# Turned strips in two PSUM banks, first distances in the units' banks, and nine idle matmuls, in a ConvNeXt block with a graph block behind it

**Trace summary.** The page is one execution under the profiler, slowest core; times in us unless marked ns, Lnnn a source line. Parts: engine busy times, 40 slices in busy tenths (PEclk is TensorE's granted clock), DMA queues, the critical chain, the costliest instruction groups (busy, mean ns, idle before and its releaser), DMA issues.

```text
span 212.3 us, 6349 instructions; the slowest of 8 cores (205.4 to 212.3 us)
## 1 busy us (share of the span) xinstructions
PE 184.1 (87%) x2514; PEld 102.6 (48%) x2514; DVE 149.0 (70%) x460; ACT 117.5 (55%) x218; POOL 49.7 (23%) x49
## 2 busy tenths in 40 slices
PE   1389759979999999999998997999999999699761
PEld 1389334435435536556554654645564545344321
DVE  0328853443241619999988979999899898898773
ACT  2003554665145256876577685667866657466560
POOL 8207700058003002343230323233023300000000
PEclk9999975797555579999999999999999999999998
DMA  7899300000034033343334534444454335443411
GB/s 210 237 327 327 130 0 3 0 2 3 2 100 103 10 90 79 76 106 81 86 92 103 144 103 103 103 107 99 105 147 102 103 103 136 110 130 89 116 55 43
DMA packets 13070, 21.58 MB, mean 102 GB/s; under 512 B 7728, under 2 KB 8752, under 8 KB 12784
## 3 DMA queue, kind: packets, MB, share of 16 engines
q1 hardware_dynamic: 13040, 21.17, 36.8%
HBM read 19.36 MB, written 1.81 MB: 100 GB/s over the span
## 4 chain that ended last, share of the span: by engine, by line
PE 46%; DMA 28%; DVE 16%; issue 5%; ACT 2%; SPq 2%; DVEq 0%; ACTq 0%
DMA idxb<-idx_d 14%; DMA idx_d<-idx 9%; PE bank L949 7%; PE bank L935 6%; PE bank L756 5%; DMA cw<-in_conv 5%; DVE idx L640 4%; PE bank L745 4%; PE bank L862 4%; PE bank L790 3%; DVE t L633 3%; PE bank L736 3%; PE bank L726 2%; PE bank L894 2%; PE bank L814 2%
## 5 line engine op out<-in xcount | busy, mean ns | idle before, releaser
L949 PE MATMUL bank<-hot,pb 64*64 64x512 bf16 x588 | 43.0, 380 | 0.7 <-PE bank L935 0.4
L341 POOL TENSOR_TENSOR rn<-nv,mhalf 112x16 f32<-112x16 f32 x7 | 21.4, 3056 | 60.7 <-DVE hsq L599 60.7
L658 DVE TENSOR_REDUCE cw<-cv 112x128 f32<-112x1152 f32 (+1 forms) x26 | 32.5, 1293 | 0.8 <-ACT cv L478 0.8
L478 ACT ACTIVATE cv<-bank 112x1024 f32<-112x1024 f32 (+1 forms) x26 | 25.8, 993 | 10.7 <-PE bank L949 9.7
L658 DVE TENSOR_REDUCE cw<-ge 112x128 f32<-112x1152 f32 x24 | 31.1, 1337 | 0.0
L935 PE MATMUL bank<-yb,wo 32*64 32x512 f32 x392 | 28.7, 631 | 2.0 <-ACT ge L478 1.0
L478 ACT ACTIVATE ge<-bank 112x1024 f32<-112x1024 f32 x24 | 24.5, 1026 | 9.1 <-PE bank L949 8.0
L633 DVE MAX8 t<-bank 128x8 f32<-128x64 f32 x98 | 15.3, 217 | 13.7 <-PE bank L862 13.3
L649 DVE TENSOR_SCALAR hot<-idxb,par 128x2048 bf16<-128x2048 uint16 (+1 forms) x25 | 18.7, 751 | 8.9 <-DMA idxb<-idx_d 8.4
L405 ACT ACTIVATE gl<-bank,b1s 96x512 f32<-96x512 f32 (+1 forms) x28 | 15.7, 626 | 13.3 <-PE bank L745 13.3
L949 PEld LDWEIGHTS bank<-hot,pb 64*64 64x64 bf16 x588 | 17.8, 105 | 8.0 <-issue 2.1
(11 more groups left out here) (98 smaller groups left out, 255.8 us busy)
## 6 DMA issues: line engine op xcount, KB each, us to landing
idxb<-idx_d SPq DMA_DIRECT2D x49, 256.0 KB, 4.1
xr<-in_xres SPq DMA_DIRECT2D x1, 1568.0 KB, 19.1
out<-x SPq DMA_DIRECT2D x7, 224.0 KB, 4.0
cw<-in_conv SPq DMA_DIRECT2D x4, 352.0 KB, 8.8
cw<-in_conv SPq DMA_DIRECT2D x1, 1408.0 KB, 9.8
cw<-in_conv SPq DMA_DIRECT2D x2, 704.0 KB, 12.1
par<-in_params SPq DMA_DIRECT2D x1, 473.0 KB, 15.8
idx_d<-idx SPq DMA_DIRECT2D x24, 8.0 KB, 3.2
```

The source lines that it names most:

```text
L341: nc.gpsimd.tensor_tensor(rn[:, :], nv[:, :], mhalf[0:KP, :], ALU.pow).then_inc(s["rn_done"], 1)
L478: nc.scalar.activation(ge[n % 2][0:GR, q, 0:V * NN, 0:NB], bank[0:GR, EB + 2 * q:EB + 2 * q + V, :].rearrange("p v (i k) -> p (v i) k", k=NB),
L658: nc.vector.tensor_reduce(og[0:GR, q, 2 * n:2 * n + V, :].rearrange("p w i -> p (w i)"), ge[n % 2][0:GR, q, 0:V * NN, :], AX, ALU.max).the ...
L949: last = mm(bank[half:half + NN, EB + 2 * q + v, :], pb[rows, n % NPB, part, q, i, :], hot[rows, n % 2, i, :, q, :], start=False, stop=par ...
```

**Timings so far.**

| what | value |
|---|---|
| spans of the eight cores | 205.4 to 212.3 us |
| TensorE busy, core 5 | 184.1 us, 87% of the span |
| VectorE, ScalarE, GpSimd busy, core 5 | 149.0, 117.5, 49.7 us |
| chain of waits that ended last, core 5 | PE 46%, DMA 28%, DVE 16% |

**Reference program.**

```python
# x: (32, 24, 56, 56); both blocks keep the shape
def L0(x):                                        # ConvNeXt block
    h = depthwise_conv7x7(x, conv_w) + conv_b
    h = layernorm_over_channels(h, eps=1e-5) * ln_g + ln_b
    h = gelu(h @ w1 + b1)                         # 24 -> 96
    h = (h @ w2 + b2) * layer_scale               # 96 -> 24
    return h + x

def L1(x):                                        # graph block
    y = (conv1x1(x, fc1_w) + fc1_b) * fc1_s + fc1_t
    nodes = windows(y, 8)                         # 49 windows of 64 nodes per image, 24 channels
    xn = nodes / norm(nodes)
    dist = |xn_i|^2 - 2 xn_i . xn_j + |xn_j|^2
    idx = top_k(-dist, 9)                         # each node's 9 nearest, itself among them
    feat = concat(x_i, x_j - x_i)                 # for each of the 9
    h = max_k gelu((feat @ ew + eb) * es + et)    # 24 + 24 -> 48
    return (conv1x1(h, fc2_w) + fc2_b) * fc2_s + fc2_t + x

out = L1(L0(x))
```

**Change tried.**

- Turned strips alternate between banks 0 and 1, so turn m waits for the copy of turn m - 2 in place of that of turn m - 1. Turn 1 is issued right behind turn 0, ahead of the first expansion; before, it came behind it.
- The distances of units 0 to 2 are formed as those of the other units, in banks 0 and 1 with no break between the halves. The first waits until all turns have been copied out. They move from rounds 4, 5 and 6 (last point) to the points (5, 0), (5, 1) and (6, 1).
- The woven steps from the first norm turn on move one point later; the last, the second residual of unit 1, falls behind the last contraction, ahead of the units.
- The idle products become nine (2, 2 and 5), write to bank 3 (`EXP_BANK[0]`), and begin when five of the seven convolution groups have left PSUM (before: six, in bank 2, from the third group on). The small product that centres `w1` moves to bank 2.

```diff
-NWARM = 6
-T_BANK = 0
-EARLY_D = 1
+T_BANK = (0, 1)
...
-MLP_AT = {(1, 1): ("fc1", 0), (2, 1): ("norm", 0), (3, 0): ("fc1", 1), (3, 1): ("turn", 0), (4, 0): ("norm", 1),
-          (4, 1): ("project", 0), (5, 0): ("resa", 0), (5, 1): ("resb", 0), (6, 0): ("turn", 1), (6, 1): ("project", 1),
-          (7, 0): ("resa", 1), (7, 1): ("resb", 1)}
-MLP_SPREAD_AT = {(3, 1): 0, (6, 0): 1}
-MLP_DIST_AT = {4: 0, 5: 1, 6: 2}
+MLP_AT = {(1, 1): ("fc1", 0), (2, 1): ("norm", 0), (3, 0): ("fc1", 1), (4, 0): ("turn", 0), (4, 1): ("norm", 1),
+          (5, 0): ("project", 0), (5, 1): ("resa", 0), (6, 0): ("resb", 0), (6, 1): ("turn", 1), (7, 0): ("project", 1),
+          (7, 1): ("resa", 1), (8, 0): ("resb", 1)}
+MLP_SPREAD_AT = {(4, 0): 0, (6, 0): 1}
+MLP_DIST_AT = {(5, 0): 0, (5, 1): 1, (6, 1): 2}
...
         def dist_of(n, v, q):
-            if n < 3:
-                return bank[:, EARLY_D, NN * (2 * q + v):NN * (2 * q + v) + NN]
             return bank[:, D_BANK[q], NN * v:NN * v + NN]
...
             def turn(m):
                 pe.wait_ge(s["hn_done"], m + 1)
-                at_least(pe, s["hnt_done"], m)
+                at_least(pe, s["hnt_done"], m - 1)
                 for j in range(GROUPS // 4):
-                    last = nc.tensor.transpose(bank[:, T_BANK, 128 * j:128 * j + 128],
+                    last = nc.tensor.transpose(bank[:, T_BANK[m % 2], 128 * j:128 * j + 128],
...
                 at_least(pe, s["idx_done"], 4 * n)
+                if n == 0:
+                    pe.wait_ge(s["hnt_done"], NSTRIP)
                 for i in range(2):
                     r = slice(NN * i, NN * i + NN)
-                    if n < 3:
-                        mm(bank[r, EARLY_D, 0:4 * NN], identb[r, r], negb[r].rearrange("p u i -> p (u i)"),
-                           start=True, stop=False, skip_group_check=True)
-                    else:
-                        for q in range(2):
...
-                if n < 3:
-                    dist_half(n, range(0, 2)).then_inc(s["dist_half"], 1)
-                    pe.wait_ge(s["dist_half"], n + 1)
-                    last = dist_half(n, range(2, IMGS))
-                else:
-                    last = dist_half(n, range(IMGS))
+                last = dist_part(n)
...
             for k in range(NCG):
                 conv(k)
+            pe.wait_ge(s["conv_left"], NFULL)
+
+            def busy(count):
+                for _ in range(count):
+                    mm(bank[:, EXP_BANK[0], 0:CW], cw[0:KC, 0, 0:128], cw[0:KC, 0, :], start=True, stop=True)
+
+            busy(2)
             pe.wait_ge(s["par_in"], 16)
             mm(bank[0:F, CON_BANK, 0:1], P("w1")[0:C, :], P("ln_b")[0:C, :], start=True, stop=True
                ).then_inc(s["lnb_dot"], 1)
-            pe.wait_ge(s["conv_left"], PB + 1)
-            for n in range(NWARM):
-                mm(bank[:, PB, 0:CW], cw[0:KC, 0, 0:128], cw[0:KC, 0, :], start=True, stop=True)
-                if n == 1:
-                    pe.wait_ge(s["w1g_set"], 1)
-                    for g in range(IMGS):
-                        r = slice(32 * g, 32 * g + 32)
-                        last = mm(bank[r, EARLY_D, 0:F], P("centre")[r, :], w1g[r, :], start=True, stop=True)
-                    last.then_inc(s["centred"], 1)
+            busy(2)
+            pe.wait_ge(s["w1g_set"], 1)
+            for g in range(IMGS):
+                r = slice(32 * g, 32 * g + 32)
+                last = mm(bank[r, PB, 0:F], P("centre")[r, :], w1g[r, :], start=True, stop=True)
+            last.then_inc(s["centred"], 1)
+            busy(5)
             pe.wait_ge(s["first_in"], 16)
             turn(0)
+            turn(1)
...
             for m in range(NSTRIP + 1):
                 if m < NSTRIP:
                     expand(m)
+                if (m, 0) in MLP_DIST_AT:
+                    dist(MLP_DIST_AT[m, 0])
                 prepare(*MLP_AT.get((m, 0), (None, 0)))
                 if m:
                     contract(m - 1)
-                if m == 0:
-                    turn(1)
                 if m + 2 < NSTRIP:
                     turn(m + 2)
                 prepare(*MLP_AT.get((m, 1), (None, 0)))
-                if m in MLP_DIST_AT:
-                    dist(MLP_DIST_AT[m])
+                if (m, 1) in MLP_DIST_AT:
+                    dist(MLP_DIST_AT[m, 1])
+            prepare(*MLP_AT[NSTRIP + 1, 0])
```

More of the change, by code:

```diff
@@ L217, in build @@
                  "nv_done", "rn_done", "hrn_done", "rne_done", "rn_mm", "rnt_done", "xa_done", "xs_done",
-                 "self_mm", "selfg_done", "dist_half", "dist_mm", "t8_done", "idx_done", "idx_out", "hot_done", "p_half", "p_mm", "hi_done",
+                 "self_mm", "selfg_done", "dist_mm", "t8_done", "idx_done", "idx_out", "hot_done", "p_half", "p_mm", "hi_done",
                  "resa_mm", "mid_done", "resb_mm", "lo_done", "own_mm", "gat_mm", "ge_done", "og_done", "fc2_mm", "fin_done",
@@ L489, in _ @@
             act.wait_ge(s["centred"], 1)
-            nc.scalar.copy(w1c[:, :], bank[:, EARLY_D, 0:F]).then_inc(s["act_set"], 1)
+            nc.scalar.copy(w1c[:, :], bank[:, PB, 0:F]).then_inc(s["act_set"], 1)
             nc.scalar.activation(warm[:, :], mhalf[:, 0:1], ACT.Gelu)
@@ L585, in take_turned @@
                 at_least(dve, s["exp_mm"], IMGS * (m - 1))
-                nc.vector.tensor_copy(hnt[:, m % 2, :], bank[:, T_BANK, 0:LT]).then_inc(s["hnt_done"], 1)
+                nc.vector.tensor_copy(hnt[:, m % 2, :], bank[:, T_BANK[m % 2], 0:LT]).then_inc(s["hnt_done"], 1)
             def residual(m):
@@ L687, in _ @@
                         take_turned(m + 2)
-                if m in MLP_DIST_AT:
-                    top8(MLP_DIST_AT[m])
-                    find8(MLP_DIST_AT[m])
+                    if (m, point) in MLP_DIST_AT:
+                        top8(MLP_DIST_AT[m, point])
+                        find8(MLP_DIST_AT[m, point])
+            prepare(*MLP_AT[NSTRIP + 1, 0])
             dve.wait_ge(s["act_set"], 2)
@@ L854, in prepare, with dist_part @@
                     fc2(st, bk)
-            def dist_half(n, images):
+            def dist_part(n):
                 for v in range(windows(n)):
                     st, w = divmod(2 * n + v, NSTRIP)
-                    for g in images:
+                    for g in range(IMGS):
                         r = slice(32 * g, 32 * g + 32)
@@ L871, in dist @@
                 at_least(pe, s["idx_done"], 4 * n)
+                if n == 0:
+                    pe.wait_ge(s["hnt_done"], NSTRIP)
                 for i in range(2):
                     r = slice(NN * i, NN * i + NN)
-                    if n < 3:
-                        mm(bank[r, EARLY_D, 0:4 * NN], identb[r, r], negb[r].rearrange("p u i -> p (u i)"),
-                           start=True, stop=False, skip_group_check=True)
-                    else:
-                        for q in range(2):
-                            mm(bank[r, D_BANK[q], 0:V * NN], identb[r, r],
-                               negb[r, 0:V, :].rearrange("p u i -> p (u i)"), start=True, stop=False,
-                               skip_group_check=True)
-                if n < 3:
-                    dist_half(n, range(0, 2)).then_inc(s["dist_half"], 1)
-                    pe.wait_ge(s["dist_half"], n + 1)
-                    last = dist_half(n, range(2, IMGS))
-                else:
-                    last = dist_half(n, range(IMGS))
+                    for q in range(2):
+                        mm(bank[r, D_BANK[q], 0:V * NN], identb[r, r],
+                           negb[r, 0:V, :].rearrange("p u i -> p (u i)"), start=True, stop=False,
+                           skip_group_check=True)
+                last = dist_part(n)
                 last.then_inc(s["dist_mm"], 1)
```

**Predicted.** Bound: the slowest core, whose end moves with the begin of its units, set by TensorE's clock. 65.4 - 1.3 + 0.7 = 64.8, plus 140.1, about 1 and 1.8 give 207.7; plus 1.3, 209.0 us, range 204.5 to 213.5.

**Effect.** Change in run time: -3.3%.

The changed kernel takes 208.01 us, the median of 4 runs (207.09 to 209.22), against 215.18 us for the kernel before on the same chip. The ratio is 0.967, with a 95% interval of 0.958 to 0.976. The profiled execution took 208.12 us, and the span of its slowest core, core 5 again, is 206.3 us. Some runs count as slow, as when the cores of one die lag behind those of the other at a lower granted clock: the ratios in this document leave them out while the medians take in all runs, so a ratio need not be the quotient of the two medians beside it, and the profiled executions of the kernel before and of three of the experiments (turns as before, the later steps alone, six products begun later) are such runs.

The account below looks back on a forecast made before the run.

Parts of the forecast that it names:

- The reason forecast: Between convolution and first unit, TensorE is nearly always busy but often at half clock; the change works on its idle gaps.
- all three gaps around the first turns: TensorE's idle 1.92, 0.87 and 0.87 us on core 5; products, second turn and dropped copy wait were to close them.
- the gap ahead of the first turn: Core 5's first gap, 1.92 us: nine idle products, 5.9 us, fill it, perhaps delaying the first turn by some tenths.
- 1.3 us for the second turn issued early: First strips: by the order of work, the second expansion comes about 1.3 us earlier; subtracted from core 4's begin of units.
- 0.7 us lost by the later woven steps: Behind the last contraction: the last residual is a step later, one more copy and product, costing some 0.7 us.
- the 6.8 us between core 5 and core 4: Begin of the units: if the clock holds, a core like 5 gains the 6.8 us by which it begins later.
- the second half-clock stretch: Half clock from 54 to 72 us, which core 4 has too, ahead of and into the units: likely stays.
- 140 us for the units on every core: Units, from first begin to end: not altered, 140.0 to 140.1 us on cores 4 and 5; 140.1 used in the sum.
- 64.8 us for the begin of the units: Begin of the first unit: core 4's 65.4 less 1.3 plus 0.7 us.
- 1 us for late loads: Added to the sum: about 1 us because the slowest core's loads come later.
- The 1.3 us added in case one core still loses its clock in the first strips: Added to 207.7 us, since one core of eight that still loses its clock sets the time.
- The worse way that was named: Gaps go, clock falls microseconds later, strips run at half clock up to the units: 217.5 us; no chance of its own.

Follow-up runs that it names:

- the later steps alone: Changed kernel with six idle products and turns as before, leaving only later woven steps and distances in the units' banks: 213.38 us against 215.81, ratio 0.986 (0.963 to 1.008).

**Why the prediction came out right in its time, and in which steps it was wrong.**

The forecast was 209.0 us with a range of 204.5 to 213.5, faster by over 1% with a chance of 0.75; 208.01 us was measured, 0.967 of the time before (0.958 to 0.976). The reason forecast was that TensorE keeps its full clock in the first strips. That is the main cause, but it did not need all three gaps around the first turns to go. The sum gave the paired turns a gain that is not there and the later woven steps a loss that was a gain on the whole, and it took for one loss of the slowest core what were two.

**What made it faster: less half-clock time before the units, and, for a smaller part, the later woven steps.** Before, six of eight cores ran below full clock between 28 and 46 us (means of 0.72 to 0.81 there); after, two did (0.91). Averaged over the cores, TensorE spent 18.2 us at half clock before the first unit, and spends 11.7 us now; the first unit begins 40.9 us behind the first turn before, 37.3 after. Of these 3.6 us some 0.7 to 1.0 belongs to the later steps (below), the rest goes with the clock.

The nine idle products alone bring the clock back: the kernel before with nine in place of six, and nothing else changed, held 1.00 on all eight cores in that stretch, had 11.8 us of half clock and its first unit at 38.3 us, 2.6 us sooner, and took 212.25 us against 215.81 (ratio 0.980, 0.967 to 0.992). But they are not the only way to it. The changed kernel with six idle products, so with the first gap open again, lost clock on four of eight cores, three of them briefly, had 13.7 us of half clock and its first unit at 37.9 us, and still took only 210.52 us against 215.81 (no interval). The parts overlap, and what each is worth beside the others is not settled by these times.

**Right: that the gap ahead of the first turn costs the clock, and that the products fill it.** An idle product was put at 0.66 us, nine at 5.9; the last five ran in 3.23 us, 0.65 each, and the gap of 1.92 us ahead of the first turn went to 0. The Trainium skill, page "TensorE: Matmul & The Clock Gate", section on the HAM clock gate in its Part 1, says that the throttled clock is the default, that activity releases it, and that the moment of the change to the full clock shifts from run to run. That activity releases it shows here only in part: core 4 of the kernel before stayed at 0.50 from 55 to 71 us, while TensorE was busy for 14.91 of these 16 us. The moment of the fall, too, shifts in this trace, between cores of one execution. With gaps of the same size ahead of the first turn (1.84 and 1.92 us) core 4 kept 1.00 while core 5 fell to 0.50 between 29 and 30 us, and cores 3 and 6 fell with gaps of 0.94 and 0.91. So the gap is what the products act on, but its size does not tell which core falls. TensorE on core 4 of the kernel before:

```profile
27.64 0.63 PE L736 MATMUL bank<-par,hn 128*128 128x128 f32 x4 [1.84 <-DVE hn L577]
...
30.18 0.66 PE L736 MATMUL bank<-par,hn 128*128 128x128 f32 x4
```

and on core 5, where the second turn took 1.12 us in place of 0.66:

```profile
29.47 1.12 PE L736 MATMUL bank<-par,hn 128*128 128x128 f32 x4
```

**Wrong: that all three gaps around the first turns had to go.** The forecast treated the gap of 1.92 us and the two of 0.87 us as one. With the turns put back as before and nine products kept, both small gaps returned as 0.88 us, and no core lost its clock from 28 to 46 us; with the paired turns and six products, four did. The trace of the kernel before shows a part of it too: the second turn of core 5 already ran at half clock, and the third gap stands behind that turn, so it cannot have brought the fall. All six cores that fell did so between 28.3 and 30.5 us, ahead of their third gap.

**Wrong: 1.3 us for the second turn issued early.** The second expansion did come sooner, by 1.14 us (3.49 us behind the first turn against 4.63 with the turns as before). But the fourth turn stands 6.62 us behind the first in both. GELU of the first strip on ScalarE starts 2.7 us behind the first turn in either kernel, and the second expansion, issued early, waits for it in four places, 1.0 us in all. The first contraction then begins 5.7 us behind the first turn in both, so the lead is gone within one strip. With the turns as before the kernel took 209.41 us against 215.81 (0.975, 0.966 to 0.985); that interval overlaps the one of the whole change, so a part of the gain for the paired turns is not shown beside nine products. Beside six they may help the clock, as they shorten the gaps: 210.52 us with them and 213.38 without, 13.7 and 15.7 us of half clock; no interval was formed between these two.

**Right for the tail, wrong in sign as a whole: 0.7 us lost by the later woven steps.** The tail did grow: two waits of 0.51 and 0.50 us now stand ahead of the first unit in place of one of 0.51, and on core 5 the first unit begins 3.39 us behind the begin of the last contraction, 2.53 before. That is 0.86 us more. But the norm's turn (L801 after) now comes behind an expansion and no longer waits for VectorE; after the change it took 0.60 us with no wait on core 5, where the kernel before has a wait of 1.35 us:

```profile
47.29 0.58 PE L803 MATMUL bank<-par,rne 112*128 112x112 f32 x4 [1.35 <-DVE rne L611]
```

The later steps also brought the wait of 2.16 us ahead of the second unit's distances. At like half-clock time (11.7 and 11.8 us) the changed kernel begins its units 1.0 us sooner than the kernel before with nine products (37.3 against 38.3 us). Single cores show much the same: with 11.1 to 11.4 us of half clock, the first unit stands 37.2 to 37.3 us behind the first turn on seven cores of three kernels that have the later steps (the changed one, and it with six products or with the turns as before), and 37.9 to 38.0 on two cores of the kernel before with nine products, 0.7 us later. As it comes out alike with the turns paired and not paired, it is put down to the later steps, with the distances in the units' banks. This is a comparison of profiled executions; as a time, the later steps alone gave 213.38 us against 215.81, with an interval (0.963 to 1.008) that does not exclude no effect.

**Luck in part: that a core that keeps its clock gains the 6.8 us between core 5 and core 4.** Before, cores 0, 1, 2, 3 and 6, which lost the clock in the first strips, began their units 40.7 to 41.6 us behind the first turn, cores 4 and 7, which kept it, 37.8. So that loss was 2.9 to 3.9 us. Core 5 began them 45.3 us behind, as its second half-clock stretch, too, began early, at 50 us, where those of the others began between 54 and 61. The forecast took both for one loss and yet let the second stretch stay. After the change no core has its second fall ahead of 52 us; that this comes of the change is not shown, as in the kernel before with nine products one core fell at 47 us and began its units 41.7 us behind the first turn.

**Right: the second half-clock stretch stays.** It was forecast at 54 to 72 us. In the changed kernel it begins between 52 and 56 us on every core and ends between 68 and 72; 9 to 12 us of it lie ahead of the first unit. What starts it was not tried; the new wait of 2.16 us stands right before it in core 5, but the kernel before has the stretch without that wait.

**Too neat: 140 us for the units on every core.** The two cores compared beforehand gave 140.0 and 140.1 us, but all eight ranged from 137.4 to 142.9, and from 136.8 to 141.9 after. The forecast put 64.8 us for the begin of the units (measured: 64.6 on the mean, 64.40 on the slowest core), then 140.1 us and 1 us for late loads, which no run here shows by themselves; the slowest core began no later than others and needed 1.8 us more for the units, where its clock was lower:

```profile
64.00:206.00 142.00, 129.72 (x2006) 0.94 0.38 98
...
64.00:206.00 142.00, 126.90 (x2006) 0.97 0.38 98
```

Core 5 and, below it, core 0 of the changed kernel, from 64 to 206 us: granted clock 0.94 and 0.97, ends at 206.3 and 201.1 us. Cores 5 and 6 have one more stretch of about 4 us at half clock amid their units (core 5 at 122 to 127 us) and needed 141.9 and 141.1 us; the other six have none and needed 136.8 to 139.4. Before, the same shows only loosely: 139.7 to 142.9 us on the three cores with such a stretch, 137.4 to 141.0 on the others. The 1.3 us added in case one core still loses its clock in the first strips were not needed either: cores 1 and 3 did lose it, for about 3.4 us, and ended at 206.1 and 204.1 us, ahead of core 5. The worse way that was named, put at 217.5 us without a working, was a clock that falls some microseconds later and stays at half up to the units; it came no nearer than that. So the sum came within 1 us because errors of either sign cancelled.

**What to carry to other kernels.**

Where TensorE is busy but at half clock, look at the gaps before the fall and fill them with idle products that end where the next real product can begin; then count the half-clock time over the whole stage, since moving a gap can move the fall rather than remove it. A turn or product issued early is worth only what its successors can use: follow it two or three steps on, to the wait that ends last there. With eight cores and a time set by the slowest, read every core, as two of them can agree by chance.

**What the runs showed of the hardware that was not expected.**

Moving a gap moved the fall. In the kernel before with its six idle products begun later, with 1.5 to 1.6 us of idle time ahead of them, so that the gap stood there rather than ahead of the first turn, the clock fell on six cores while the idle products ran, held 1.00 (0.98 or 0.99 on two cores) from 28 to 46 us, and fell between 45 and 49 us on all eight, with 16 to 23 us of half clock from 48 us to the first unit. A full clock in the stretch that one looks at came with a longer half clock behind it.

TensorE can be nearly always busy and stay at half clock: 23.09 of 24 us busy, with a granted clock of 0.51, on core 5 of that kernel. And the same program on eight cores differs: with the turns as before and nine products, three cores had only about 3.4 us of half clock between 48 us and their first unit, the other five 9.6 to 11.4.
